# Graph layer on one core: edge tiles on multiples of 128, visited once for each node block they touch, with the layer-0 gathers taken per tile into slots

## The diff under test

A tile now starts at a multiple of 128 edges (831 tiles), and a tile that holds edges of several node blocks is visited once for each of them; the number of visits (T) stays 880 in 220 groups. In the backward pass GpSimd gathers each of the tiles once (832 gathers in place of 880) into one of 64 slots, which lie in blocks 17 to 48 of the node table. It waits for visits that were done, for its own earlier gathers and for copied indices. ScalarE loads, once in a round of two groups, twelve entries of a new table: the slot of each visit and the number of landed gathers that each group needs. The gather indices come from one load of the records in tile order, which TensorE turns at the end of the forward pass. After the last visit the blocks 17 to 48 of x are loaded again, ahead of the first layer norm. The start tables are worked out with two small matmuls in a row. Some semaphores of the second layer norm are shared with those of the first.

```diff
...
-    T = -(-((E + NB * (P - 1)) // P) // (DEEP * UNROLL)) * DEEP * UNROLL
+    NT = -(-E // P)
+    T = -(-(NT + NB - 1) // (DEEP * UNROLL)) * DEEP * UNROLL
...
-        xg = [ring[:, q * UNROLL * H:(q + 1) * UNROLL * H] for q in range(2)]
+        SLOT_GROUPS = 16
+        SLOTS = SLOT_GROUPS * UNROLL
+        GATHER_GROUPS = -(-NT // UNROLL)
+        assert H == P and SLOTS >= NB - 1 + 3 * UNROLL and GATHER_GROUPS % SLOT_GROUPS == 0
+        SLOT_BLOCK = NB - SLOTS * H // C
+        slots = nodes[:, SLOT_BLOCK * C:NB * C]
+        first_again, second_again = (SLOT_BLOCK, 4 * BN), (4 * BN, NB - 1)
+        assert 2 * BN <= SLOT_BLOCK < 4 * BN < NB - 1
+        packed_idx = acc1[:, 13 * EC:13 * EC + T].bitcast(I32)
+        assert GATHER_GROUPS * UNROLL + SLOTS // 2 <= T
+        slot_idx = sb("slot_idx", [P, SLOTS], I32)
...
+        FIRST_TURNED = 4
+        quarter = NBX * W0 // DEEP
+        chunk_rec = [acc0[:, 2 * quarter + 4 * P * c:2 * quarter + 4 * P * (c + 1)] for c in range(CHUNKS - 1)] + [upd_t]
...
+            with sp.Fori(0, DEEP) as i:
+                load_records(i)
+            sp.wait_ge(src_counted, 1)
+            sp.wait_ge(gate_lin, RK)
+            for c in range(CHUNKS):
+                sp.dma_start(chunk_rec[c][0:CHUNK_TILES[c], :], rec_dram[c * P * P:(c * P + CHUNK_TILES[c]) * P, :].rearrange(
+                    "(t p) f -> t (p f)", p=P)).then_inc(packed_in, 16)
+            with sp.Fori(DEEP, PAIRS) as i:
+                load_records(i)
...
+            sp.wait_ge(x_scaled, G + 3)
+            for h, (first, end) in enumerate((first_again, second_again)):
+                sp.dma_start(tiles(nodes[:, first * C:end * C], end - first), x[first * P:end * P, :].rearrange("(b p) c -> p b c", p=P)
+                             ).then_inc(x_again[h], 16)
+            sp.dma_start(nodes[0:LAST, (NB - 1) * C:NB * C], x[(NB - 1) * P:N, :]).then_inc(x_again[1], 16)
...
-            for m in range(2, DEEP):
-                pool.wait_ge(rows_stored[m], 16 * UNROLL * ROUNDS)
-
-
-            def gather_rows(n, q):
-                pool.wait_ge(idx_ready, n)
-                pool.wait_ge(x_scaled, n)
-                pool.sem_inc(wait_holder, 1)
-                for s in range(UNROLL):
-                    pool.indirect_dma_start(xg[q][:, s * H:(s + 1) * H], None, x_halves,
-                                            bass.IndirectOffsetOnAxis(ap=gather_idx[q][:, s:s + 1], axis=0)
-                                            ).then_inc(x_gathered[q], 16)
-
-            with pool.Fori(0, PAIRS) as i:
-                for q in range(2):
-                    gather_rows(i * 2 + (q + 1), q)
+
+
+            def copy_slot_indices(first, half):
+                pool.tensor_copy(slot_idx[:, half * (SLOTS // 2):(half + 1) * (SLOTS // 2)], packed_idx[:, ds(first, SLOTS // 2)]
+                                 ).then_inc(slot_idx_copied, 1)
+
+            pool.wait_ge(packed_idx_ready, 3)
+            pool.tensor_copy(slot_idx[:, 0:SLOTS // 2], packed_idx[:, 0:SLOTS // 2]).then_inc(slot_idx_copied, 1)
+
+            def gather_slots(j, first=False):
+                for k in range(SLOT_GROUPS):
+                    q = k % 2
+                    pool.wait_ge(x_scaled, j * SLOT_GROUPS + (k + 1))
+                    if k >= 2 or not first:
+                        pool.wait_ge(x_gathered[q], j * (SLOT_GROUPS // 2 * GATHERED) + k // 2 * GATHERED)
+                    if k % (SLOT_GROUPS // 2) == 0:
+                        pool.wait_ge(slot_idx_copied, j * 2 + (k // (SLOT_GROUPS // 2) + 1))
+                    if k == 2:
+                        copy_slot_indices(j * SLOTS + SLOTS // 2, 1)
+                    elif k == SLOT_GROUPS // 2 + 2:
+                        copy_slot_indices(j * SLOTS + SLOTS, 0)
+                    else:
+                        pool.sem_inc(wait_holder, 1)
+                    for s in range(k * UNROLL, (k + 1) * UNROLL):
+                        pool.indirect_dma_start(slots[:, s * H:(s + 1) * H], None, x_halves,
+                                                bass.IndirectOffsetOnAxis(ap=slot_idx[:, s:s + 1], axis=0)
+                                                ).then_inc(x_gathered[q], 16)
+
+            gather_slots(0, first=True)
+            with pool.Fori(1, GATHER_GROUPS // SLOT_GROUPS) as j:
+                gather_slots(j)
...
-            def indices0(i, q, peel=False):
-                if not peel:
-                    act.wait_ge(x_gathered[q], i * (16 * UNROLL))
-                act.activation(gather_idx[q][:, :], rec_col(i, q, 1), ACT.Copy, scale=2.0, bias=1.0).then_inc(idx_ready, 1)
...
-            act.sem_inc(x_scaled, 2)
+            act.sem_inc(x_scaled, 3)
...
+            def packed_indices(part, first, columns_of_bank):
+                act.wait_ge(packed_turned, part)
+                act.activation(packed_idx[:, first:first + (columns_of_bank.stop - columns_of_bank.start)],
+                               type_bank_forward[:, columns_of_bank], ACT.Copy, scale=2.0, bias=1.0).then_inc(packed_idx_ready, 1)
...
+            def known_slots(i):
+                most = GATHER_GROUPS // 2 * GATHERED
+                known = columns(mybir.EngineType.Activation, slot_table, i * (2 * UNROLL + 4), 2 * UNROLL + 4, most)
+                why = "the table holds only multiples of a row that lie in the slots"
+                return [([nc.s_assert_within(c, min_val=0, max_val=(SLOTS - 1) * H, skip_runtime_bounds_check_because=why)
+                          for c in group[0:UNROLL]],
+                         [nc.s_assert_within(a, min_val=GATHERED, max_val=most) for a in group[UNROLL:]])
+                        for group in (known[0:UNROLL + 2], known[UNROLL + 2:])]
+
+            def backward(i, q, known, first=False, last=False):
                 n = i * 2 + (q + 1)
-                act.wait_ge(x_scaled, n)
+                cols, arrived = known[q]
+                act.wait_ge(x_scaled, n + 1)
                 act.copy(weight[q][:, :], rec_col(i, q, 2)).then_inc(weight_ready, 1)
                 act.wait_ge(weight_ready, n + G)
-                act.wait_ge(x_gathered[q], i * (16 * UNROLL) + 16 * UNROLL)
+                for p in range(2):
+                    act.wait_ge(x_gathered[p], arrived[p])
+                    act.sem_inc(wait_holder, 1)
                 act.wait_ge(summed, n)
                 for s in range(UNROLL):
-                    scaled = act.mul(xs[q][:, s * W0:s * W0 + H], xg[q][:, s * H:(s + 1) * H], weight[q][:, s:s + 1])
+                    scaled = act.mul(xs[q][:, s * W0:s * W0 + H], slots[:, ds(cols[s], H)], weight[q][:, s:s + 1])
                 scaled.then_inc(x_scaled, 1)
-                if not last:
-                    indices0(i + 1, q)
...
+            known = known_slots(0)
             for q in range(2):
-                backward(0, q, first=True)
+                backward(0, q, known, first=True)
             with act.Fori(1, PAIRS - 1) as i:
+                known = known_slots(i)
                 for q in range(2):
-                    backward(i, q)
+                    backward(i, q, known)
+            known = known_slots(PAIRS - 1)
             for q in range(2):
-                backward(PAIRS - 1, q, last=True)
...
-            link(dve.tensor_scalar(starts_i[0:NBX, 0:1], starts[0:NBX, 2:3], float(P - 1), None, ALU.add))
-            link(dve.tensor_scalar(starts_i[0:NBX, 1:2], starts_i[0:NBX, 0:1], P.bit_length() - 1, None,
-                                   ALU.arith_shift_right))
-            dve.tensor_copy(starts[0:NBX, 3:4], starts_i[0:NBX, 1:2]).then_inc(starts_done, 1)
-            dve.wait_ge(starts_done, 1)
+            dve.sem_inc(starts_done, 1)
+            dve.wait_ge(starts_summed, 1)
+            link(dve.tensor_scalar(starts_i[0:NBX, 0:1], bank[4][0:NBX, 0:1], 0.0, None, ALU.add))
+            link(dve.scalar_tensor_tensor(out=starts_i[0:NBX, 1:2], in0=bank[4][0:NBX, 0:1], scalar=float(P - 1),
+                                          in1=starts[0:NBX, 2:3], op0=ALU.add, op1=ALU.add))
+            link(dve.tensor_scalar(starts_i[0:NBX, 0:2], starts_i[0:NBX, 0:2], P.bit_length() - 1, None, ALU.arith_shift_right))
+            dve.tensor_tensor(starts[0:NBX, 3:4], starts_i[0:NBX, 1:2], starts_i[0:NBX, 0:1], ALU.subtract).then_inc(starts_done, 1)
+            dve.wait_ge(starts_done, 2)
+            link(dve.tensor_copy(starts[0:NBX, 4:5], starts_i[0:NBX, 0:1]))
             link(dve.scalar_tensor_tensor(out=starts[0:NBX, 1:2], in0=unreached[0:NBX, :], scalar=float(T), in1=starts[0:NBX, 3:4],
                                           op0=ALU.mult, op1=ALU.add))
-            dve.wait_ge(starts_summed, 1)
-            link(dve.tensor_copy(starts[0:NBX, 4:6], bank[4][0:NBX, 0:2]))
-
-            link(dve.scalar_tensor_tensor(out=starts[0:NBX, 0:1], in0=starts[0:NBX, 5:6], scalar=-float(P), in1=starts[0:NBX, 4:5],
-                                          op0=ALU.mult, op1=ALU.add))
```

(135 more changed lines are left out.)

1 line of the change is left out of this document (removed).

## What the kernel has to compute

```python
N, C, E, R = 6250, 256, 106250, 500
# layer 0
x_fwd = segment_sum(w * x[dst, :128], src) / clip(deg_src, 1)
x_bwd = segment_sum(w * x[src, 128:], dst) / clip(deg_dst, 1)
x = layernorm(x + concat(x_fwd, x_bwd))
# layer 1
m = clifford_linear(x[src] * rel[edge_type], msg_w, msg_b)
m = m * sigmoid(rel[edge_type] @ gate_w.T + gate_b)
m = m * max(deg_src[src] * deg_dst[dst], 1) ** -0.5
x = layernorm(x + clifford_linear(x + segment_sum(m, dst), upd_w, upd_b))
```

## The kernel as it stood

| | before |
|---|---|
| median of 3 executions | 3653.79 us (3652.78 to 3658.51) |
| profiled execution, its own time | 3660.8 us |
| its span | 3658.8 us |
| TensorE busy | 2887.3 us, 79% |
| VectorE busy | 2637.3 us, 72% |
| GpSimd busy | 2580.5 us, 71% |
| ScalarE busy | 1468.0 us, 40% |
| DMA over the span | 138 GB/s |
| granted TensorE clock, mean | 0.977 |

### Profiler output for the unedited kernel

The page is one execution under the profiler, slowest core; times in us unless marked ns, Lnnn a source line. Parts: engine busy times, 40 slices in busy tenths (PEclk is TensorE's granted clock), DMA queues, the critical chain, the costliest instruction groups (busy, mean ns, idle before and its releaser), DMA issues.

```text
span 3658.8 us, 96904 instructions
## 1 busy us (share of the span) xinstructions
PE 2887.3 (79%) x22380; PEld 2324.8 (64%) x22381; DVE 2637.3 (72%) x9272; ACT 1468.0 (40%) x5424; POOL 2580.5 (71%) x2666
## 2 busy tenths in 40 slices
PE   7988899989988677777777777558788877777776
PEld 4888788878877566666666666435555554444445
DVE  7666666666666566666666666788888878787788
ACT  3665566656656444444444444421111111111105
POOL 2777777777777777777777777447777777777770
PEclk8999999999999899999999999879999999999999
DMA  5333333333322344444444444346556556565552
GB/s 140 109 106 106 102 106 106 106 103 106 106 101 100 121 144 143 141 144 141 142 144 142 142 144 140 114 152 181 174 174 181 173 174 178 173 182 174 173 179 72
DMA packets 375748, 506.44 MB, mean 138 GB/s; under 512 B 186608, under 2 KB 234296, under 8 KB 375596
## 3 DMA queue, kind: packets, MB, share of 16 engines
q0 software_dynamic: 98736, 234.36, 22.8%
q1 hardware_dynamic: 207465, 178.27, 16.8%
q10 hardware_dynamic: 69520, 93.50, 7.2%
HBM read 345.52 MB, written 160.33 MB: 138 GB/s over the span
## 4 chain that ended last, share of the span: by engine, by line
issue 24%; DMA 19%; POOL 19%; SPq 17%; DVE 14%; PE 3%; DVEq 2%; ACT 1%; POOLq 0%; ACTq 0%
POOL ring L605 17%; DMA ring<-scaled_nodes,gather_idx 13%; SPq L464 10%; SPq L415 6%; DMA records<-edge_records 5%; DVE product L1379 4%; DVE acc L1393 2%; POOL rows_by_source L590 2%; DVE ring L1367 1%; DVE product L1384 1%; SPq L451 1%; DVE onehot_w L1360 1%; DMA rows_by_source<-ring,scatter_idx 1%; DVEq L415 1%; DVE stats L1293 1%
## 5 line engine op out<-in xcount | busy, mean ns | idle before, releaser
L624 POOL DMA_INDIRECT ring<-scaled_nodes,gather_idx x880 | 858.1, 975 | 370.9 <-issue 361.1
L590 POOL DMA_INDIRECT rows_by_source<-ring,scatter_idx x880 | 870.2, 989 | 296.9 <-issue 184.8
L1575 PE MATMUL bank<-rel_parts,acc 125*128 125x258 bf16 x7920 | 963.3, 274 | 125.4 <-DVE acc L1146 123.7
L605 POOL DMA_INDIRECT ring<-in_x_dram,gather_idx x880 | 839.0, 953 | 285.3 <-issue 285.0
L1575 PEld LDWEIGHTS bank<-rel_parts,acc 125*128 125x128 bf16 x7920 | 757.2, 98 | 272.4 <-DVE acc L1146 165.0
L1750 PE MATMUL bank<-product,onehot_w 128*128 128x257 f32 x1760 | 503.6, 409 | 178.5 <-DVE product L1379 174.1
L1750 PEld LDWEIGHTS bank<-product,onehot_w 128*128 128x128 f32 x1760 | 292.2, 194 | 296.8 <-issue 201.5
L1717 PE MATMUL bank<-rel_parts,ring 125*128 125x257 bf16 x2640 | 379.4, 280 | 91.8 <-DVE ring L1367 91.8
L1230 DVE TENSOR_TENSOR acc<-acc,bank 128x129 f32 x880 | 255.0, 290 | 244.6 <-PE bank L1638 156.9
L876 ACT CAST gather_idx<-records 128x4 int32 (+1 forms) x220 | 43.3, 197 | 957.3 <-DMA ring<-scaled_nodes,gather_idx 957.3
L1393 DVE TENSOR_TENSOR acc<-acc,bank 128x257 f32 x880 | 367.9, 418 | 71.6 <-PE bank L1750 14.0
(11 more groups left out here) (223 smaller groups left out, 3982.4 us busy)
## 6 DMA issues: line engine op xcount, KB each, us to landing
ring<-early_relation_rows SPq DMA_DIRECT2D x220, 387.0 KB
ring<-rows_by_source SPq DMA_DIRECT2D x220, 325.0 KB
early_relation_rows<-product ACTq DMA_DIRECT2D x220, 258.0 KB
early_relation_rows<-product ACTq DMA_DIRECT2D x220, 129.0 KB
records<-edge_records SPq DMA_DIRECT2D x880, 2.0 KB
rows_by_source<-ring,scatter_idx POOLq DMA_INDIRECT x880
ring<-in_x_dram,gather_idx POOLq DMA_INDIRECT x880
ring<-scaled_nodes,gather_idx POOLq DMA_INDIRECT x880
```

The lines of the kernel that those rows point to most:

```text
L590: pool.indirect_dma_start(row_dram, bass.IndirectOffsetOnAxis(ap=scatter_idx[m][:, s:s + 1], axis=0), out_rows[m][:, s * W0:(s + 1) * W0], ...
L605: pool.indirect_dma_start(xg[q][:, s * H:(s + 1) * H], None, x_halves, bass.IndirectOffsetOnAxis(ap=gather_idx[q][:, s:s + 1], axis=0)).th ...
L624: pool.indirect_dma_start(hg[q][:, s * W1:(s + 1) * W1], None, h_dram, bass.IndirectOffsetOnAxis(ap=gather_idx[q][:, s:s + 1], axis=0)).th ...
L1575: mm = pe.matmul(banks[t][:, 0:W1], early_onehot[q][:, c0:c0 + P], rel_part[part][:, k * W1:(k + 1) * W1], start=(part == 0 and k == 0), s ...
```

## On the chip

The edit cost 1.4% of the run time.

The changed kernel takes 3708.95 us (3703.77 to 3711.75) beside 3655.5 us of the kernel before in the same comparison: ratio 1.0144, 95% interval 1.0131 to 1.0158, so 1.4% slower. Its profiled execution spans 3709.7 us, 50.9 us more than before.

A forecast was written before the change was run, and what follows sets the result against it. Once gathers no longer set the pace, the TensorE-VectorE ring was to bound the backward pass at 4.98 us a group: 25 us saved, less 6 us for reloading x and 3 us for tables and hand-over, 16 us net; 3638 us, between 3605 and 3672.

The forecast's parts named there:

- 25 us saved in the backward pass: Backward pass: 220 groups at 4.98 us take 1096 us, so about 25 us are saved, not 61.
- 9 us lost around it: Around the backward pass: 6 us for the second load of x, 3 us for table work and hand-over.
- The ring of TensorE and VectorE: Backward pass: sums, adds, one-hots, multiply, next sums; 5.16 us a group before, 4.98 us once free of gathers.
- the 61 us for 48 gathers fewer: GpSimd, backward pass: the saving if gathers alone set the pace, at 1.275 us for each of 880.
- ScalarE's slack: Backward pass: 1.47 us in a group that ScalarE waits for a gather, set against a twelve-register load of 0.34 to 1.21 us.
- this way to be slower: ScalarE becomes the limit: load of 1.2 us, two more waits, about 0.7 us in each of 110 rounds, near 3715 us.
- Second load of x, 6 us: Mostly under the layer norm's first two batches: 4.1 MB, some 30 us, stores queue behind it; 6 us lost.
- Table work and hand-over, 3 us: Table work at the start and the hand-over: 3 us lost.
- the sum had 16 us: Whole kernel: 16 us saved after the losses for the second load of x, table work and hand-over.
- Forward pass and layer 1 unchanged: Forward pass and layer 1 keep their 220 groups.
- The rival that GpSimd's waits for visits, with three groups of lead, set the pace: Backward pass, from the experiments: slot waits set the pace; without the load, less than 15 us under the changed kernel.

## Looking back

### Why the prediction was wrong

The main cause: the kernel became slower because ScalarE, once in a round of two groups, loads twelve table entries into registers between its cast and its next scaling. With this load and its checks taken out (fixed columns scaled, waits counted from the loop variable) the kernel took 3622.96 us, 2.3% less than the changed kernel and 0.9% less than the kernel before, and the backward pass 1094.8 us in place of 1176.8 us; with the load issued twice the kernel took 3883.39 us. The run without the load leaves out, beside the load and its four checks, the addressing by register and the two waits' loaded counts. These two cost at most 0.13 us a round: from the weights to the scaling 0.38 and 0.31 us in the two groups with them, 0.34 and 0.22 us without. The load was not taken out with its checks left in; the two are priced together.

The prediction expected 3638 us, between 3605 and 3672, as the sum of 25 us saved in the backward pass and 9 us lost around it; it put ScalarE's added work at nothing.

**The ring of TensorE and VectorE limits the pass once the gathers don't: right.** The ring is a circle of waits: in it TensorE sums, VectorE adds the sums and makes the one-hots of the next group, TensorE multiplies relation rows and only then sums again. The prediction put it at 4.98 us a group, against 5.10 us for four gathers, so that most of the 61 us for 48 gathers fewer would not show and 25 us would be saved; without the load it was 5.00 us (1094.8 us over 219 groups), and the pass was 23.3 us shorter than before. With the ring cut on top (TensorE's relation rows wait for ScalarE's cast instead of VectorE's one-hots) the pass fell to 1058.8 us, so of the 59 us that the gathers offered the ring kept 36 us. In the kernel before, the ring ran almost at the gathers' pace: with the same cut there alone the ratio to the kernel before was 0.9992 (0.9981 to 1.0002).

**ScalarE's slack: this step failed.** The forecast let the new load disappear in ScalarE's slack: it set a load of 0.34 to 1.21 us, as VectorE's loads take, against 1.47 us that ScalarE waited for a gather in one group. But the load stands at the head of the round, ahead of the other group, and there the kernel before shows less (L792 copies the weights, L797 scales):

```profile
1700.25 0.20 ACT L792 COPY weight<-records 128x4 f32 x1 [0.26 <-issue]
...
1701.41 1.28 ACT L797 ACTIVATE ring<-ring,weight 128x128 f32<-128x128 f32 x4 [0.96 <-DMA ring<-in_x_dram,gather_idx]
```

The row is a typical one: over 86 rounds between 1300 and 2250 us the median of this wait is 0.95 us at the head of the round and 1.35 us in the other group. From the weights to the scaling 0.96 us were free, and 0.38 us of them the change needs for its waits: 0.58 us of slack. The stand ahead of the weights grew from 0.26 to 1.52 us, by 1.26 us: the load's 0.79 us, 0.22 us of checks (4 times 38 + 18 ns), and some 0.25 us of control around them. 1.26 less 0.58 is 0.68 us late in a round. Against the pass without the load a round is 0.75 us longer; of these, 0.63 us are TensorE's wait for the scaling (68.0 us in 108 waits, the one at the start left out), and 0.09 us the eight matmuls behind a wait, which take 1.15 us in place of 1.06 us. A second load found no slack left: it made ScalarE's stand 1.27 us longer and TensorE's wait 1.28 us. Against the kernel before the pass grew by 58.7 us, 0.53 us a round.

The slack of 0.96 us at the right place was to be read before, and so was that the load joins a chain of ScalarE that TensorE's relation rows start and its next sums end; the lengths of the load, its checks and its waits were not.

The prediction did name this way to be slower and priced it at 3715 us, near the measured 3708.95 us. That is in part luck. It took 0.7 us a round beyond a slack of 1.47 us; with a load of 1.2 us this needs about 0.97 us for the two waits, and no row gives that. The load was shorter, the waits too, and the slack smaller.

The Trainium skill, Perfetto Trace Analysis, section Identifying the Most-Contended Engine, names the engine with the highest occupancy as the one to work on first. This trace doesn't agree: from 1500 to 2000 us of the changed kernel ScalarE is the least busy of the four (205.5 us of 500; TensorE's matmuls 370.7 us, GpSimd 354.9 us, VectorE 325.6 us), and it was the load in its chain, which isn't counted as busy, that set the pace.

**Second load of x, 6 us: mis-sized.** From the statistics of the first norm to the first gather of layer 1 it was 61.6 us after 61.1 us, and from the last scaling to the statistics 10.2 us after 8.7 us, 2.0 us more together. No wait of VectorE for this load shows there.

**Table work and hand-over, 3 us: wrong sign at the start.** The first scaling starts 6.3 us earlier, at 1216.0 us; in the other traces with the new start it lies between 1210.7 and 1220.7 us, with the old one at 1222.3 and 1225.1 us. Why was not followed up. With the 23.3 us of the pass this is why the kernel without the load saved 34 us, where the sum had 16 us.

**Forward pass and layer 1 unchanged: right** within 2.9 us for layer 1 (1152.5 us after 1155.4 us).

**The rival that GpSimd's waits for visits, with three groups of lead, set the pace (it was raised after the result): fell.** With the same slots and waits of GpSimd but no load, its waits for ScalarE fell from 84.6 to 6.4 us. They were a consequence of late scalings.

Left open: how the load could be placed so that it costs nothing. Moved behind the scalings it took 2.6 us and the kernel 3764.84 us; other places, or fewer values, were not tried.

### What to carry to other kernels

Work added to an engine that is 40% busy is paid, beyond the slack at that place, where that engine's instructions lie in a chain that another engine waits for; read the slack at the exact place of the loop round, from the instruction before it to the wait after it, not from another group of the same round. Before counting what a transfer saved is worth, look for the second chain of the same period: here a ring of two engines at 5.0 us a group kept 36 of 59 us. To price a part, take it out and double it, and look in the trace whether the doubled part is there.

### What the runs showed of the hardware

- The length of a register load depends on what its engine has just done: the load of twelve entries on ScalarE took 0.79 us behind a cast that had ended, and 2.6 us when it was issued at 1708.4 us, behind four scalings that still ran; it ended 2.0 us after the last of them (1711.0 against 1709.0 us). Why was not tried.
- Checks of loaded values are run by the chip: 38 and 18 ns for each checked value, 0.22 us for four in a round here.
- TensorE's granted clock over the backward pass differed between the runs; the values are means between its levels of 1.2 and 2.4 GHz. It was 1.00 before and after the change, 0.96 with the load moved, where TensorE waited 204.6 us for the type column, and 0.91 with two loads, where it waited 221.4 us for the scaling. It was 0.97 in the fastest run, without the load and with the ring cut, where TensorE waited 130.4 us for the scaling. So part of what these two slower kernels lost is slower matmuls: with two loads eight of them took 1.92 us in some rounds, 1.15 us in others. What share that is was not separated.
